# Source ids of the one-hot gather: broadcast by TensorE into PSUM as f16 instead of by DMA into SBUF, and the one-hots built one step ahead

### What is the reference?

```python
h = x
for _ in range(2):
    m_ij = relu(concat([h[src], h[dst], edge_attr]) @ We1 + be1) @ We2 + be2   # 103125 edges
    h = h + segment_sum(m_ij, dst, 3125)
x = layernorm(x + h + bias)
# layer 1: gcn_conv with norm = dinv[src] * w * dinv[dst]; relu; + x; layernorm
```

### Which lines change?

The ids of the own chunks are cut once into `own_ids`, one f16 column for each group (id minus 1600, so that every value is exact in f16). TensorE transposes such a column, broadcast over 128 columns, against an f16 identity, four times a batch, into the upper free PSUM bank (`ps_ids`). VectorE compares from there. The DMA that brought the ids to all lanes, and the conversion of them to f16, are gone. The quarters of `shot` are built one step earlier than before. The last batch is taken out of the loop.

```diff
-        sbc16 = sb("sbc16", [P, 4, P], f16)
+        own_ids = sb("own_ids", [P, NG], f16)
+        ident16 = sb("ident16", [P, P], f16)
-        sbc = gatq[:, 0:4, :].bitcast(i32)
+        ps_ids = ps[:, 7, :].bitcast(f16)[:, 0:4 * P]
...
-                    def source_ids(q):
-                        sp.wait_ge(sbc_cut, batch(p, q))
-                        row = src_row[bass.ds(q * (4 * GE) + 3 * GE, 4 * GE)].rearrange("(a j e) -> a j e", a=1, e=GE)
-                        sp.dma_start(sbc, row[:, :, OWN_AT * P:].to_broadcast([P, 4, P])).then_inc(sbc_in, 16)
...
+                    def turn_ids(q):
+                        for i in range(4):
+                            col = own_ids[:, bass.ds(q * 4 + 3 + i, 1)].to_broadcast([P, P])
+                            tr = nc.tensor.transpose(ps_ids[:, i * P:(i + 1) * P], col, ident16[:, :])
+                        tr.then_inc(ids_turned, 1)
...
                         pe.wait_ge(shot_made, done + 1)
+                        if j == 3 and not (type(q) is int and q == BATCHES - 1):
+                            turn_ids(q + 1)
...
                         own_hots(0, 0)
+                        own_hots(1, 0)
 
                     def own_hots(j, q):
                         done = batch(p, q) * 4 + j
                         if j == 0:
-                            dve.wait_ge(sbc_in, batch(p, q) * 16 + 16)
-                            if not (p == 0 and type(q) is int and q == 0):
-                                dve.wait_ge(shot_made, done)
-                            V.tensor_scalar(sbc16[:, :, :], sbc, float(MID), None, ALU.subtract).then_inc(sbc_cut, 1)
-                            dve.wait_ge(sbc_cut, batch(p, q) + 1)
+                            dve.wait_ge(ids_turned, batch(p, q) + 1)
                         if not (p == 0 and type(q) is int and q == 0 and j < 2):
                             dve.wait_ge(own_mm, done - 1)
                         t0, n = PARTS4[j]
                         for t in range(t0, t0 + n):
-                            last = V.tensor_scalar(shot[j % 2][:, t - t0, :, :], sbc16[:, :, :], row_id[:, t:t + 1],
-                                                   None, ALU.is_equal)
+                            last = V.tensor_scalar(shot[j % 2][:, t - t0, :, :].rearrange("p j e -> p (j e)"), ps_ids,
+                                                   row_id[:, t:t + 1], None, ALU.is_equal)
                         last.then_inc(shot_made, 1)
...
-                        if q is not None:
-                            own_hots(j, q)
+                        if q is not None and j < 3:
+                            own_hots(j + 1, q)
+                        elif q is not None and not (type(q) is int and q == BATCHES - 1):
+                            own_hots(0, q + 1)
```

More of the change, by code:

```diff
@@ L245, in build @@
         w_kept = sem("w_kept")
-        sbc_in = sem("sbc_in")
-        sbc_cut = sem("sbc_cut")
+        ids_kept = sem("ids_kept")
+        ids_turned = sem("ids_turned")
         shot_made = sem("shot_made")
@@ L344, in groups, with four @@
             step(2, 0, 2, 3, 0)
-            with eng.Fori(1, BATCHES) as q:
+            def four(q):
                 step(q * 4 - 1, 1, q * 2, 0, q)
@@ L349, in groups @@
                 step(q * 4 + 2, 0, q * 2 + 2, 3, q)
+            with eng.Fori(1, BATCHES - 1) as q:
+                four(q)
+            four(BATCHES - 1)
             for g in range(4 * BATCHES - 1, NG):
@@ L463, in load @@
                         sp.dma_start(lhs[s][W:W + CE, :], eaT[:, bass.ds(g * GE, GE)]).then_inc(ea_in[s], 16)
-                        if j == 0 and q is not None:
-                            source_ids(q)
                         if type(g) is int and g == 0:
@@ L479, in _ @@
                     if p < 2:
[L480 to L485, removed]
                         groups(sp, load)
@@ L760, in _ @@
                     if p < 2:
+                        if p == 0:
+                            pe.wait_ge(ids_kept, 2)
+                        else:
+                            pe.wait_ge(dchain, 1)
+                        turn_ids(0)
                         products(0, 0, 1, 1, 0)
@@ L1151, in _ @@
                     if p == 0:
+                        V.tensor_scalar(own_ids[:, :].unsqueeze(2),
+                                        srcs.rearrange("r (g c) -> r g c", c=CH)[:, :, OWN_AT:], float(MID), None,
+                                        ALU.subtract).then_inc(ids_kept, 1)
+                        V.tensor_copy(ident16[:, :], ident[:, :]).then_inc(ids_kept, 1)
                         weight_left(0)
```

### Where does the old version spend its time?

The page is one execution under the profiler, slowest core; times in us unless marked ns, Lnnn a source line. Parts: engine busy times, 40 slices in busy tenths (PEclk is TensorE's granted clock), DMA queues, the critical chain, the costliest instruction groups (busy, mean ns, idle before and its releaser), DMA issues.

```text
span 2607.9 us, 52936 instructions
## 1 busy us (share of the span) xinstructions
PE 2238.8 (86%) x15384; PEld 1692.4 (65%) x15384; DVE 1472.5 (56%) x4618; ACT 703.0 (27%) x1927; POOL 1857.8 (71%) x1765
## 2 busy tenths in 40 slices
PE   2799989988999989888989989889888769998896
PEld 2466656666666667566666656666665659988885
DVE  2655555555555554265545445544544379887785
ACT  1211111111111111121111111111111168887784
POOL 2677777777777777277777777777777647776762
PEclk8799999999999997589999989999999679998987
DMA  5333333333333333243333334333343321121211
GB/s 123 92 102 93 98 98 96 97 94 100 97 96 101 99 94 95 65 119 105 104 99 103 104 96 103 104 99 98 102 104 99 79 58 50 50 52 46 54 47 44
DMA packets 181878, 231.87 MB, mean 89 GB/s; under 512 B 75000, under 2 KB 133231, under 8 KB 181620
## 3 DMA queue, kind: packets, MB, share of 16 engines
q0 software_dynamic: 56000, 114.80, 17.7%
q1 hardware_dynamic: 118580, 111.47, 16.2%
q10 hardware_dynamic: 7168, 4.09, 0.6%
HBM read 220.06 MB, written 10.12 MB: 88 GB/s over the span
## 4 chain that ended last, share of the span: by engine, by line
POOL 44%; issue 33%; PE 11%; DVE 6%; DMA 3%; DVEq 1%; ACT 1%; POOLq 1%; SPq 0%; ACTq 0%
POOL gat L540 44%; PE ps L719 2%; PE ps L709 2%; PE ps L610 2%; PE ps L660 1%; DMA gat<-dst_row 1%; DMA gat<-z_dram,idx 1%; DVE khots L1277 1%; PE ps L797 1%; DVE msg L1282 1%; DMA cbase_dram<-cint 1%; DVE xTs L1279 1%; PE ps L793 1%; DVE hT L1279 1%; PE ps L628 0%
## 5 line engine op out<-in xcount | busy, mean ns | idle before, releaser
L540 POOL DMA_INDIRECT gat<-p_dram,idx x1422 | 1525.1, 1072 | 503.3 <-issue 430.3
L660 PE MATMUL ps<-node_a,x 128*128 128x512 bf16 x2400 | 783.7, 411 | 187.3 <-DVE node_a L1228 186.9
L660 PEld LDWEIGHTS ps<-node_a,x 128*128 128x128 bf16 x2400 | 238.7, 105 | 488.4 <-DVE node_a L1228 205.0
L660 PE MATMUL ps<-node_a,adj 128*128 128x512 bf16 x1200 | 489.5, 408 | 0.0
L1247 DVE TENSOR_TENSOR msg<-ps,gat 128x512 f32<-128x512 f32 (+1 forms) x404 | 250.8, 621 | 368.4 <-DMA gat<-p_dram,idx 349.5
L600 PEld LDWEIGHTS ps<-rhs,lhs 96*128 96x128 f32 x3232 | 408.2, 199 | 57.2 <-DVE lhs L1187 26.3
L540 POOL DMA_INDIRECT gat<-z_dram,idx x328 | 322.7, 984 | 163.7 <-issue 99.8
L600 PE MATMUL ps<-rhs,lhs 96*128 96x128 f32 x3232 | 411.9, 282 | 28.4 <-DMA rhs<-q_dram 26.8
L1187 DVE TENSOR_SCALAR lhs<-dbc,base_p 64x1024 f32<-64x1024 int32 x202 | 154.8, 766 | 473.5 <-DMA dbc<-dst_row 412.0
L610 PE MATMUL ps<-hot,msg 128*128 128x64 f32 x3232 | 411.6, 283 | 11.4 <-ACT msg L902 11.4
L610 PEld LDWEIGHTS ps<-hot,msg 128*128 128x128 f32 x3232 | 392.6, 198 | 19.6 <-ACT msg L902 12.9
(11 more groups left out here) (149 smaller groups left out, 1913.8 us busy)
## 6 DMA issues: line engine op xcount, KB each, us to landing
dbc<-dst_row SPq DMA_DIRECT2D x202, 256.0 KB
lhs<-eaT SPq DMA_DIRECT2D x202, 128.0 KB
gat<-p_dram,idx POOLq DMA_INDIRECT x1422
gatq<-src_row SPq DMA_DIRECT2D x48, 256.0 KB
rhs<-q_dram SPq DMA_DIRECT2D x202, 32.0 KB
gat<-z_dram,idx POOLq DMA_INDIRECT x328
idx<-src_g SPq DMA_DIRECT2D x243, 4.0 KB
p_dram<-node_a ACTq DMA_DIRECT2D x12, 256.0 KB, 3.3
```

Source lines behind the costliest of these rows:

```text
L540: return pool.indirect_dma_start(out=out_, out_offset=None, in_=table, in_offset=bass.IndirectOffsetOnAxis(ap=index, axis=0))
L660: mm = nc.tensor.matmul(ps_own, p_part[k][:, t, :], shot[j % 2][:, t - t0, :, :].rearrange("p j e -> p (j e)"), start=(t == 0 and k == 0), ...
```

### How long did it take before?

| | before |
|---|---|
| time, median of 3 runs | 2621.99 us (2620.33 to 2626.52) |
| the profiled execution's own time | 2609.7 us |
| its span | 2607.9 us |
| TensorE (PE) busy | 2238.8 us, 86% |
| GpSimd (POOL) busy | 1857.8 us, 71% |
| VectorE (DVE) busy | 1472.5 us, 56% |
| ScalarE (ACT) busy | 703.0 us, 27% |
| chain that ended last | POOL 44%, issue 33%, PE 11%, DVE 6% |
| mean granted TensorE clock | 0.903 |

### What did the forecast say?

GpSimd's issue of gathers was taken to bound the first two passes. Gains of 58 and 33 us, less some 5 to 10 us of added work, summed to about -82 us: 2540 us, range 2495 to 2600 us.

### What happened to the run time?

The edit saved 4.6% of the run time.

| | before | after |
|---|---|---|
| time, median of 4 runs | 2622.12 us (2620.33 to 2626.52) | 2499.7 us (2496.84 to 2503.66) |
| ratio of the times | 1 | 0.9537, 95% interval 0.9519 to 0.9555 |
| span of the profiled execution | 2607.9 us | 2495.0 us |
| GpSimd busy | 1857.8 us | 1744.7 us |
| VectorE busy | 1472.5 us | 1578.0 us |

What follows compares the result with a forecast made beforehand.

Steps and rivals of the forecast that it cites:

- GpSimd's issue of the gathers sets the pace: First two passes: GpSimd idles almost only for the fixed 0.30 us gap; seven gathers take 9.81 and 9.44 us a step.
- The compares hold GpSimd up: VectorE's six compares of f16 ids in SBUF were taken to hold up GpSimd's gathers in the first two passes.
- one gather in most steps is stretched to about 2.5 us: First two passes: in most steps one gather lasts about 2.5 us, ending just after VectorE's six f16 compares from SBUF.
- Read from PSUM they don't: If compares with ids in PSUM no longer block GpSimd, steps fall to about 9.21 us in pass 0, 9.1 in pass 1.
- The step ahead gives nothing by itself: One-hots built a step earlier remove TensorE's 187 us wait, but gain nothing by themselves while GpSimd is slower.
- -58 us in pass 0, -33 us in pass 1: Gain over 96 steps each: pass 0 from 9.81 to about 9.21 us a step, pass 1 from 9.44 to about 9.1.
- Some 5 to 10 us: Cost of the four transposes of a batch and the second quarter built before each pass.
- The way to a slower kernel: PSUM compares at 0.68 us make VectorE the limit at some 10.2 us a step, 2690 us; slower had chance 0.10.

### Why was the prediction right, and where its sum was too small?

The main cause of the gain is that VectorE's compares no longer read the source ids from SBUF, and so no longer block GpSimd while it issues gathers: the time that gathers took beyond their undisturbed 0.94 us fell by 114 us, and the profiled span by 113 us. With the compares put back on an SBUF copy of the ids, all else left as changed, 0.9912 of the time before is needed instead of 0.9537.

- "GpSimd's issue of the gathers sets the pace": right. Over both gather passes its idle time is still almost all the fixed 0.30 us between two gathers, and the length of the passes followed the length of the gathers (-112 and -114 us).
- "The compares hold GpSimd up": right. Six unused f16 compares of 128x512 from SBUF, added to each step of the changed kernel, raised the time to 1.0163 of the kernel before, whether they stood in front of the kernel's own compares or behind them (1.0161). Four more from PSUM, which take VectorE as long, gave 0.9620. Too strong was "one gather in most steps is stretched to about 2.5 us": only 63 gathers of pass 0 and 25 of pass 1 lasted over 2 us, and each pass has 96 steps with such compares.
- "Read from PSUM they don't": right. The gathers that overlapped both the destination one-hots and the compares spent 141 us beyond their 0.94 us with the ids in SBUF (175 gathers) and 33 us with the ids in PSUM (185 gathers). The Trainium skill, SBUF — State Buffer, section "SBUF: two separate sides", says that a two-port VectorE operation and GpSimd share one port pair under an exclusive lock, and that GpSimd then can't write the descriptors of a DMA; VectorE: DVE Perf Modes, section "Why PSUM operands drop a tier" of the Trainium skill, says that an operand in PSUM rules the two-port modes out. The traces agree: six compares take 1.65 us from SBUF and 2.43 us from PSUM, 0.13 us more for each, and an estimate from that page's four and two elements a cycle at 0.96 GHz is 128 cycles or 0.133 us. No run had an f16 compare from SBUF in the slower form, so the traces alone don't tell the source from the form. They do show that reading SBUF isn't enough: the adds take one operand from SBUF and one from PSUM, and in the changed kernel 292 gathers overlapped them and no one-hots, none longer than 0.95 us.
- "The step ahead gives nothing by itself": right within the noise. With compares from SBUF, the ratio is 0.9912 (0.9885 to 0.9939) with the one-hots built one step ahead and 0.9947 (0.9926 to 0.9968) without. With the ids in PSUM and the one-hots built in the step that uses them it is 0.9520 (0.9498 to 0.9542) against 0.9537 (0.9519 to 0.9555), though TensorE waits 85 us instead of 14 for them. That step isn't needed for the gain.
- "-58 us in pass 0, -33 us in pass 1": the term of pass 0 was mis-sized. Pass 1 gave -31 us, pass 0 -82 us. The forecast took a step of pass 0 from 9.81 to 9.21 us. Behind the first 28 gathers of the pass it went from 9.82 to 8.97 us, so the rate before was right and the rate after was too high by 0.24 us, some 24 us over the pass. It was read from 27 gathers at the pass's end, where no source ids are compared. These keep their own rate: the same 27 take 9.21 us a step before and 9.26 us after. Of the 1.9 us that they were stretched before, 0.8 lie beside the int32 compare of destination ids and 1.0 beside the scatter one-hots, which the forecast didn't name. Why both cost less in the other steps of the changed kernel (0.24 us a step) isn't shown.
- "Some 5 to 10 us" for the transposes and for the second quarter ahead of each pass: right. The first gather starts 1.0 us later, and the first 28 gathers take 50.2 us instead of 49.2 in pass 0 and 52.0 instead of 48.0 in pass 1, 6 us in all. Without the quarter made ahead they take 45.2 and 45.3 us.
- The profiled spans lost 113 us and the medians 122 us, as the profiled execution of the kernel before took 2609.7 us and its median is 2622. These 9 us are part of the gap to the forecast of -82 us. The removed transfers were given no gain: with the source and the step ahead undone and the transfers gone the ratio is 0.9947, some 14 us. Whether they give that in the changed kernel too isn't shown: the gathers' stretch fell by 114 us and the span by 113 us, which leaves them little.
- The way to a slower kernel, "compares up to 0.68 us apart" and then 10.2 us a step and 2690 us, didn't come: they are 0.39 us apart, (2.43 - 0.467) / 5. VectorE got 105 us more work and had room for it. Even 1.6 us a step more of them cost only 0.9%. The 2690 us don't follow from the 10.2 us either: against 9.81 and 9.44 us, in 96 steps each, these would add 37 and 73 us, which gives 2732 us.

### What carries over to other kernels?

When gathers are issued by GpSimd and it paces the kernel, look in the timeline for the gathers that last longer than the rest and for the VectorE instruction at whose end they end: a slower form of that instruction can make the kernel faster, as the compares here did at 0.39 us instead of 0.26. Compare what an added copy of the suspect costs with an equally long one that reads elsewhere; this separates what the instruction reads from the time that it takes. Take the rate after the change from steps that look like those it will run in: 27 gathers at the end of a pass were not such steps. Taking away another engine's wait (187 us of TensorE's here) bought nothing while that engine wasn't the one that ends the step.

### What did the runs show of the hardware?

- One gather can be held up by a whole row of VectorE instructions, not by one: it took 2.47 us instead of 0.94 us beside one int32 compare and six f16 compares from SBUF.
- It depends on when the two meet. Of the gathers that started more than 0.5 us behind the start of six added f16 compares from SBUF, while these ran, none of 124 lasted over 0.96 us; one that started 0.10 us behind it took 2.37 us.
- The compares can lose time too: beside gathers that kept their 0.94 us, three of them took 0.97 and 1.06 us instead of 0.86 us.
- Other VectorE work that reads SBUF stretches gathers as well: a gather beside the f32 scatter one-hots, whose two inputs lie in SBUF, took 1.38 us. An f32 add with one input in SBUF and one in PSUM doesn't: none of 292 gathers beside it lasted over 0.95 us.
- A 128x512 compare of f16 comes every 0.39 us from PSUM, against 0.26 us from SBUF ((1.65 - 0.357) / 5). One add of f32 operands of that size from PSUM and SBUF takes 0.67 us.
- Even VectorE work whose output nothing uses can be dear: 1140 f16 compares from SBUF, 0.26 us each, cost some 165 us.
